# xg's product with W3 ahead of the first pair of V, statistics three pairs ahead, and ScalarE centring pairs 1 and 2 of x

### What does this kernel compute?

```python
def _L0_gnn_ref(input, adj, x, weight, bias):       # input = h; x = xg, 4096 x 256
    support = jnp.concatenate((adj @ input, adj, x), axis=1)
    return support @ weight + bias
# layernorm has no learned scale or shift
h = jnp.maximum(_layernorm(x, axis=-1), 0.0)
return x + _L0_gnn_ref(h, adj, xg, weight, bias)
# = x + adj @ V + xg @ W3 + bias   with   V = h @ W1 + W2
```

### What was edited?

xg's first two blocks and its second half are loaded by ScalarE's queue in three pieces, w3 and w1 by SP's queue, w3 first. TensorE does xg's first half high by W3 ahead of the first transposes, then the rest of xg around the first projection. ScalarE centres pairs 1 and 2 with a negated mean that DVE makes. Statistics and centring run three pairs ahead of the loop, not four. In the first two steps of the loop TensorE does all high products of a chunk, then the next transpose, then all low ones, then the projection; the two extra warm-up matmuls go.

```diff
@@ -186,6 +190,13 @@
+        def centred(eng, s):
+            if s in (1, 2):
+                eng.wait_ge(xcs_ready, s)
+            else:
+                eng.wait_ge(xc_ready, max(s - 1, 1))
         @block.sync
...
@@ -198,11 +209,11 @@
+            sp.dma_start(w3raw, w3).then_inc(w3_loaded, 16)
             load_x(0)
-            sp.dma_start(w3raw, w3).then_inc(w3_loaded, 16)
+            sp.dma_start(w1raw, w1).then_inc(w1_loaded, 16)
             load_x(1)
             load_w2(0)
-            sp.dma_start(raw[:, 0, 2:4], xg[0, :, 2:4]).then_inc(raw_loaded[0], 16)
             load_chunk(1)
...
@@ -311,8 +322,9 @@
         def _(act):
-            act.dma_start(w1raw, w1).then_inc(w1_loaded, 16)
-            act.dma_start(raw[:, 0, 0:2], xg[0, :, 0:2]).then_inc(xg_half_loaded, 16)
+            act.dma_start(raw[:, 0, 0:1], xg[0, :, 0:1]).then_inc(xg0_loaded, 16)
+            act.dma_start(raw[:, 0, 1:2], xg[0, :, 1:2]).then_inc(xg1_loaded, 16)
+            act.dma_start(raw[:, 0, 2:4], xg[0, :, 2:4]).then_inc(raw_loaded[0], 16)
             act.wait_ge(eps_ready, 1)
...
@@ -335,15 +347,15 @@
-            def xg_high(half):
-                b = slice(2 * half, 2 * half + 2)
-                if half == 0:
-                    act.wait_ge(xg_half_loaded, 16)
-                    nc.scalar.activation(aH[:, 0, 0:1], raw[:, 0, 0:1], ACT.Copy).then_inc(xg0H_ready, 1)
-                    b = slice(1, 2)
-                else:
-                    act.wait_ge(raw_loaded[0], 16)
-                nc.scalar.activation(aH[:, 0, b], raw[:, 0, b], ACT.Copy).then_inc(aH_ready, 1)
+            def xg_high(loaded, b, done):
+                act.wait_ge(loaded, 16)
+                nc.scalar.activation(aH[:, 0, b], raw[:, 0, b], ACT.Copy).then_inc(done, 1)
+            def a_high_first():
+                raw_in(act, 1)
+                for b in (slice(A11, A21 + 1, 2), slice(A22, A12 + 1, 2)):
+                    nc.scalar.activation(high_of(1)[:, b], raw_of(1)[:, b], ACT.Copy).then_inc(aH_ready, 1)
...
@@ -373,6 +385,15 @@
+            def centre_pair(s):
+                b = s % 2
+                act.wait_ge(nmean_ready, s)
+                if s >= 2:
+                    act.wait_ge(hT_ready, s - 1)
+                for k in range(2):
+                    last = nc.scalar.activation(xc[:, b, k], X[:, s % XRING, k], ACT.Identity, bias=nmean[:, b, k:k + 1])
+                last.then_inc(xcs_ready, 1)
             def deviation(s):
...
@@ -402,22 +423,24 @@
+            act.wait_ge(w3_loaded, 16)
+            nc.scalar.activation(V[:, :, PAIRS, 0, :], w3raw, ACT.Copy).then_inc(w3H_ready, 1)
+            xg_high(xg0_loaded, slice(0, 1), xg0H_ready)
+            xg_high(xg1_loaded, slice(1, 2), aH_ready)
             act.wait_ge(w1_loaded, 16)
             nc.scalar.activation(w1H[:], w1raw, ACT.Copy).then_inc(w1H_ready, 1)
             deviation(0)
+            xg_high(raw_loaded[0], slice(2, 4), aH_ready)
             h_high_first()
-            act.wait_ge(w3_loaded, 16)
-            nc.scalar.activation(V[:, :, PAIRS, 0, :], w3raw, ACT.Copy).then_inc(w3H_ready, 1)
-            xg_high(0)
-            xg_high(1)
+            centre_pair(1)
             deviation(1)
+            h_high(1)
             v_high(0)
-            h_high(1)
-            a_high(1)
+            a_high_first()
+            centre_pair(2)
             deviation(2)
             h_high(2)
             v_high(1)
-            deviation(3)
             for t in range(PAIRS):
...
@@ -430,8 +453,8 @@
                     t4_high(t - 2)
-                if t + 4 < PAIRS:
-                    deviation(t + 4)
+                if t + 3 < PAIRS:
+                    deviation(t + 3)
             for c in range(PAIRS + 2, CHUNKS):
...
@@ -471,11 +494,9 @@
-            def xg_low(half):
-                b = slice(2 * half, 2 * half + 2)
-                dve.wait_ge(aH_ready, half + 1)
-                nc.vector.tensor_tensor(aL[:, 0, b], raw[:, 0, b], aH[:, 0, b].bitcast(f32), ALU.subtract)\
-                    .then_inc(aL_ready, 1)
+            def xg_low(high, n, b, done):
+                dve.wait_ge(high, n)
+                nc.vector.tensor_tensor(aL[:, 0, b], raw[:, 0, b], aH[:, 0, b].bitcast(f32), ALU.subtract).then_inc(done, 1)
...
@@ -496,6 +517,17 @@
                 nc.vector.tensor_scalar(xc[:, 0, 1], X[:, 0, 1], mv[:, 0, 1, 0:1], None, ALU.subtract).then_inc(xc_ready, 1)
+            def negate_means(s):
+                b = s % 2
+                dve.wait_ge(bn_ready, s + 1)
+                if s >= 2:
+                    dve.wait_ge(rstd_ready, s - 1)
+                for k in range(2):
+                    last = nc.vector.bn_aggr(mv[:, b, k, :], bn[:, b, k, :])
+                last.then_inc(mv_ready, 1)
+                dve.wait_ge(mv_ready, s + 1)
+                nc.vector.tensor_scalar(nmean[:, b], mv[:, b, :, 0], -1.0, None, ALU.mult).then_inc(nmean_ready, 1)
...
@@ -591,45 +623,43 @@
+            dve.wait_ge(w3H_ready, 1)
+            nc.vector.tensor_tensor(V[:, :, PAIRS, 1, :], w3raw, V[:, :, PAIRS, 0, :].bitcast(f32), ALU.subtract)\
+                .then_inc(w3L_ready, 1)
+            xg_low(xg0H_ready, 1, slice(0, 1), xg0L_ready)
             centre_first()
+            xg_low(aH_ready, 1, slice(1, 2), aL_ready)
             dve.wait_ge(w1H_ready, 1)
             nc.vector.tensor_tensor(w1L[:], w1raw, w1H[:].bitcast(f32), ALU.subtract).then_inc(w1L_ready, 1)
             h_low_first()
+            xg_low(aH_ready, 2, slice(2, 4), aL_ready)
             invert(0)
-            dve.wait_ge(w3H_ready, 1)
-            nc.vector.tensor_tensor(V[:, :, PAIRS, 1, :], w3raw, V[:, :, PAIRS, 0, :].bitcast(f32), ALU.subtract)\
-                .then_inc(w3L_ready, 1)
             moments(1)
-            centre(1)
-            xg_low(0)
+            negate_means(1)
             v_full(0)
-            xg_low(1)
             invert(1)
+            h_low(1)
             v_low(0)
-            h_low(1)
             moments(2)
-            centre(2)
+            negate_means(2)
             a_low(1)
             h_low(2)
+            invert(2)
             v_full(1)
-            invert(2)
             moments(3)
             v_low(1)
             centre(3)
-            invert(3)
             for t in range(PAIRS):
-                if t + 4 < PAIRS:
-                    moments(t + 4)
-                if 1 < t + 1 < PAIRS:
-                    if t > 1 and t + 2 < PAIRS:
-                        h_low(t + 2)
+                if t and t + 3 < PAIRS:
+                    moments(t + 3)
+                if t and t + 2 < PAIRS:
+                    h_low(t + 2)
+                if t and t + 1 < PAIRS:
                     v_low(t + 1)
-                if t + 4 < PAIRS:
-                    centre(t + 4)
+                if t and t + 3 < PAIRS:
+                    centre(t + 3)
                 if t < PAIRS - 1:
                     a_low(t + 2)
-                if t == 0:
-                    h_low(3)
                 if t == 0 and 0 in FAST:
...
@@ -638,8 +668,8 @@
                     v_full(t + 2)
-                if t + 4 < PAIRS:
-                    invert(t + 4)
+                if t + 3 < PAIRS:
+                    invert(t + 3)
             for c in range(STEPS, CHUNKS):
...
@@ -704,6 +730,55 @@
                     last.then_inc(summed, 4)
+            def xg_first_high():
+                pe.wait_ge(w3H_ready, 1)
+                for rows in range(2):
+                    pe.wait_ge((xg0H_ready, aH_ready)[rows], 1)
+                    for part in range(2):
+                        if rows == 0 and part == 1:
+                            pe.wait_ge(w3L_ready, 1)
+                        for nh in range(2):
+                            nc.tensor.matmul(acc[:, rows * 2 + nh], of_v(0, 0, nh)[part], high_of(0)[:, block_of(0, 0, rows)],
+                                             start=part == 0, stop=False)
+            def xg_first_low():
+                for rows in range(2):
+                    pe.wait_ge((xg0L_ready, aL_ready)[rows], 1)
+                    for nh in range(2):
+                        low_term(rows * 2 + nh, of_v(0, 0, nh), 0, block_of(0, 0, rows))
+            def xg_second_high():
+                pe.wait_ge(aH_ready, 2)
+                for rows in range(2):
+                    for nh in range(2):
+                        high_terms(rows * 2 + nh, of_v(0, 1, nh), 0, block_of(0, 1, rows))
+            def xg_second_low():
+                pe.wait_ge(aL_ready, 2)
+                for rows in range(2):
+                    for nh in range(2):
+                        last = low_term(rows * 2 + nh, of_v(0, 1, nh), 0, block_of(0, 1, rows))
+                last.then_inc(summed, 4)
+            def all_high(c):
+                g = first_group(c)
+                for kh in range(2):
+                    pe.wait_ge(aH_ready, 2 * g + 1 + kh if c == 1 else 2 * g + 2)
+                    for rows in range(2):
```

(45 more changed lines are left out.)

### What does the profiler show before the change?

One profiled execution on the slowest core, in us unless ns is written; L12 is line 12 of the kernel. 1 busy time (PEld: TensorE's weight loads), 2 busy tenths in 40 slices (PEclk: granted clock), 3 DMA queues, 4 the chain that ended last, 5 costly groups with the idle time before them and its releaser, 6 DMA issues.

```text
span 398.0 us, 4976 instructions
## 1 busy us (share of the span) xinstructions
PE 391.4 (98%) x1833; PEld 325.2 (82%) x1833; DVE 345.2 (87%) x393; ACT 210.9 (53%) x210; POOL 69.3 (17%) x158
## 2 busy tenths in 40 slices
PE   8899999999999999999999999999999999999996
PEld 7788888888888888888888888888888888888885
DVE  4999989888758799999998679999998589999953
ACT  4546463553545657547564556646654544755700
POOL 3539452543600000000021000000030100000030
PEclk9999999999999999999999999999999999999999
DMA  7957665775635996663689984654689974465263
GB/s 255 414 203 280 226 249 198 294 260 186 226 118 171 361 270 255 259 229 146 221 313 262 281 325 156 240 210 135 283 299 279 276 314 172 147 221 213 95 102 110
DMA packets 18009, 92.08 MB, mean 231 GB/s; under 512 B 2064, under 2 KB 2320, under 8 KB 8848
## 3 DMA queue, kind: packets, MB, share of 16 engines
q1 hardware_dynamic: 15264, 80.48, 54.6%
q0 software_dynamic: 2432, 10.49, 11.6%
q10 hardware_dynamic: 288, 0.79, 0.7%
HBM read 84.41 MB, written 9.44 MB: 236 GB/s over the span
## 4 chain that ended last, share of the span: by engine, by line
PE 90%; DVE 6%; DMA 2%; issue 1%; SPq 0%; DVEq 0%
PE acc L661 28%; PE acc L660 28%; PE acc L664 28%; DMA X<-xn 2%; PE acc L805 1%; PE acc L798 1%; PE acc L799 1%; PE acc L780 1%; DVE bn L483 1%; DVE aL L465 1%; DVE vf L542 1%; DVE xc L512 1%; DVE hL L521 1%; DVE aL L477 1%; PE acc L732 0%
## 5 line engine op out<-in xcount | busy, mean ns | idle before, releaser
L660 PE MATMUL acc<-aH,V 128*128 128x512 f32 x428 | 169.0, 395 | 0.2 <-ACT aH L342 0.2
L661 PE MATMUL acc<-aH,V 128*128 128x512 f32 x428 | 167.6, 392 | 0.0
L465 DVE TENSOR_TENSOR aL<-raw,aH 128x2048 fp32r<-128x2048 f32 (+1 forms) x67 | 137.2, 2071 | 11.5 <-ACT aH L328 11.5
L328 ACT ACTIVATE aH<-raw 128x2048 fp32r<-128x2048 f32 (+1 forms) x67 | 116.6, 1742 | 34.2 <-PE acc L664 33.5
L664 PE MATMUL acc<-aL,V 128*128 128x512 f32 x428 | 122.6, 391 | 1.4 <-DVE aL L477 1.4
L664 PEld LDWEIGHTS acc<-aL,V 128*128 128x128 f32 x428 | 80.3, 188 | 19.4 <-DVE aL L477 1.8
L660 PEld LDWEIGHTS acc<-aH,V 128*128 128x128 f32 x428 | 80.4, 188 | 16.9 <-issue 0.3
L661 PEld LDWEIGHTS acc<-aH,V 128*128 128x128 f32 x428 | 80.4, 188 | 16.7
L471 DVE TENSOR_TENSOR aL<-S,aH 128x2048 fp32r<-128x2048 f32 x27 | 61.7, 2287 | 9.6 <-ACT aH L336 9.6
L334 ACT ACTIVATE aH<-S 128x1024 fp32r<-128x1024 f32 x27 | 28.7, 1063 | 65.2 <-PE acc L664 52.5
L454 DVE TENSOR_TENSOR S<-raw 128x1024 f32<-128x1024 f32 x27 | 33.1, 1225 | 2.5
(11 more groups left out here) (90 smaller groups left out, 314.2 us busy)
## 6 DMA issues: line engine op xcount, KB each, us to landing
raw<-adj SPq DMA_DIRECT2D x64, 1024.0 KB, 5.2
X<-xn SPq DMA_DIRECT2D x16, 256.0 KB, 5.4
w2s<-w SPq DMA_DIRECT2D x16, 256.0 KB, 2.7
raw<-xg SPq DMA_DIRECT2D x3, 1024.0 KB, 4.9
out<-res POOLq DMA_DIRECT2D x3, 1024.0 KB, 8.8
out<-res POOLq DMA_DIRECT2D x8, 256.0 KB, 8.6
res<-xt POOLq DMA_DIRECT2D x1, 1024.0 KB, 7.7
res<-S POOLq DMA_DIRECT2D x4, 256.0 KB, 3.8
```

Source lines behind the costliest of these rows:

```text
L328: nc.scalar.activation(high_of(g)[:, 0:blocks], raw_of(c)[:, 0:blocks], ACT.Copy).then_inc(aH_ready, 2)
L465: nc.vector.tensor_tensor(low_of(g)[:, 0:blocks], raw_of(c)[:, 0:blocks], high_of(g)[:, 0:blocks].bitcast(f32), ALU.subtract).then_inc(aL_ ...
L660: nc.tensor.matmul(acc[:, bank], weights[0], high_of(g)[:, b], start=first, stop=False)
L661: return nc.tensor.matmul(acc[:, bank], weights[1], high_of(g)[:, b], start=False, stop=False)
```

### How long did it take before?

| what | us |
|---|---|
| median of 3 runs | 399.66 (399.32 to 400.31) |
| the profiled execution: time, span | 399.8, 398.0 |
| TensorE busy in the span | 391.4 (98%) |
| DVE busy, ScalarE busy | 345.2, 210.9 |
| TensorE in the loop of pass 0: one 128x512 product, step from one to the next | 0.40 long, 0.23 apart |
| a projection (12 products of 256 columns); a transpose of a pair | 1.56; 0.44 |
| low half of xg (DVE, 128x1024) | 1.22 |
| low part of a pair of h; `v_full` (DVE) | 0.68; 0.86 |
| high part of V, of w1 or of w3 (ScalarE, 128x512) | 0.63 |
| high part of a whole chunk (ScalarE, 128x2048) | 1.90 |
| first warm-up matmul; first transpose | 1.54; 5.40 (start) |

### What was expected?

TensorE, without an idle row from 12.28 to 32 us, was taken as the bound, with 2.8 us to gain at best. Chunk 2 starting at 27.2 against 25.69 us loses 1.5 us, never regained: forecast 401.1 us, range 398.6 to 402.6.

### Faster or slower?

The edit cost 1.5% of the run time.

The changed kernel takes 405.29 us (median of 5 runs, 404.99 to 407.56) against 399.72 us before, a ratio of 1.0149 (95% interval 1.0130 to 1.0168): 5.6 us slower where 1.4 us had been forecast, and outside the range.

The account below looks back on a forecast made before the run.

Parts of the forecast that it names:

- xg's first products would start near 5.5 us: Start of the kernel: with w3 and xg loaded first, xg's first eight high products can start near 5.5 us.
- chunk 1 would start near 18.1 us: Chunk 1 on TensorE: starts near 18.1 us with the third transpose still ahead, against 18.31 with it done.
- The ScalarE part of the sum: ScalarE before the first ReLU: w1 near 9.4, its conversion 0.63, xg's second half 1.06, ending near 11.3 us.
- chunk 2 waits for its conversion: v_full(1) behind h_low(2), waiting for a late transpose: chunk 2 ready near 26.8 us, where TensorE alone would be at 25.6.
- nothing else would be lost in the loop: Loop after chunk 2: TensorE stays full, so nothing later gives back the 1.5 us lost; no further loss counted.
- The strongest way to the faster side: Start: xg's second half and w1 land by 8 us, chain shortens 2 us or more, waits vanish; time 398.2 us.
- 2.8 us of possible gain: TensorE before chunk 2: 1.43 us wait, 0.15 ahead of first product, about 1.2 around warm-up and first transposes; at best 2.8.

Follow-up runs that it names:

- second profile: Both kernels run and profiled once more, each unchanged: before 399.14 us, changed 405.43 us.

### Why the forecast had the direction right and the size wrong

**The main cause of the measured outcome is two setbacks of about 3 us each to the work on the first pairs.** One is the new head: with the new loads and xg's early products alone, the kernel took 404.4 us against 399.8, and reached the end of pass 0 3.0 to 3.7 us late. The other is the new order of the first two loop steps with statistics three pairs ahead: alone it took 403.1 us and reached the same point 2.3 to 2.9 us late. Together the loss there is 5.6 us (6.2 in the first profiles), and nothing after 53 us gives it back, because TensorE is idle for only 0.7 us from there to 390 us (first profile). In the times, the parts alone cost 4.6 and 3.3 us, more than the whole, so that they come near it at the end of pass 0 is in part luck and the exact split stays open; the share of ScalarE's centring was not tried alone.

**Step that failed: xg's first products would start near 5.5 us.** They started at 7.66 us (7.54 in a second profile). The forecast put no load time behind this figure. Before, ScalarE began its first conversion at 4.29 us, but it could start on w3, first in its queue, only at 6.37. From 1.5 to 4.5 us the loads moved 159 GB/s on average in the changed kernel and 294 in the kernel before (158 and 306 in the second profiles). Why these loads are slower was not tried.

**Step that failed: chunk 1 would start near 18.1 us.** It started at 20.88 us (19.71 in the second profile, 18.31 and 17.65 before). The ScalarE part of the sum was right: w1 was forecast near 9.4 and converted at 9.51, xg's second half was forecast to end near 11.3 and ended at 11.31. What was left out is TensorE's own queue. Transposes and the first projection stand behind xg's products, which began late and ran at half rate (about 0.44 us from one to the next, not 0.23); the first projection began at 15.45 us, not 6.65 as before. ScalarE had pair 1 centred by 16.43 us (15.84 in the second profile), but its transpose began at 17.81 (16.65), and chunk 1 had to wait for the second projection, 1.8 us, behind that pair's ReLU. The half rate is a large part of this miss: with warm-up products through the wait the eight products took 2.10 us, not 3.75, chunk 1 started at 18.75 us and pass 0 ended 1.0 to 2.1 us earlier. It is not the main cause of the time, as that kernel still took 405.2 us, with 1.0 us of waits for stores in later passes.

**The engines that feed TensorE began on the first pair later, too.** DVE began at 7.03 us, with w3, where it had begun at 4.12 with the statistics of pair 0; ScalarE put w3, two blocks of xg, w1 and xg's second half ahead of the first ReLU, which moved from 6.12 to 11.88 us. The Trainium skill says of this, in PSUM — Partial Sum Buffer, section Engine vs sequencer instructions, that the queues of ScalarE and VectorE are strict first-in first-out; the trace agrees, since ScalarE stands idle 2.64 us for w3 with nothing behind it served. Up to 45 us DVE waited 13.6 us in the changed kernel and 5.2 before. But in the changed kernel the chain of waits runs through TensorE's queue until 25 us and not through DVE; with the new head alone, where TensorE ran at the full rate and DVE still centred pairs 1 and 2, it runs through the load of w1 until 9.56 us, ScalarE and then DVE.

**Step that held: chunk 2 waits for its conversion.** `v_full` of pair 1 stands behind a low part that waits for a transpose behind sixteen products; forecast 1.2 us of wait, measured 1.54. With `v_full` and V's high part moved ahead, that wait vanished and pass 0 ended 2.0 us earlier, 0.6 of it already there before chunk 1. The measured time came down only to 404.9 us; in that run TensorE waited 1.2 us for a store later on.

**Step that failed: nothing else would be lost in the loop.** The forecast put the later steps at nothing, as TensorE stays full. But TensorE also waited 0.87 us at the projection of pair 4 and 0.28 at that of pair 5, and between the transposes of pairs 4 and 6 the changed kernel lost 1.3 us. The new order puts the transpose of pair 3 in the middle of its step (33.68 us) and the old order puts that of pair 4 at the start of the next (37.60). ScalarE's ReLU follows both at once, but DVE's low parts start 6.7 us apart (34.94 and 41.65), because a whole step of DVE's work lies between them. The second wait belongs to the three-pair distance: with four pairs ahead it is gone, and that step takes 7.38 us instead of 7.93.

The strongest way to the faster side, loads landing by 8 us, did not come about: ScalarE could start on w1 only at 9.51 us and on xg's second half, behind it, at 10.25. The 1.43 us wait and the two extra warm-up pieces that the forecast counted in its 2.8 us of possible gain did go, but longer idle times came in their place: 2.35 us ahead of xg's first products and 0.69 ahead of the second projection.

### What carries over to other kernels?

When early work is moved ahead on one engine, write down the new first instruction and the new loads of every engine that feeds it, and follow the next two or three items through each queue, the consumer's own queue included; an order that fills one engine's idle time can start the pacing engine later. Where a new order hands over to an old one, look at the spacing of the shared steps: two requests 3.9 us apart to an engine whose step is 6.7 us long make a wait. And compare kernels at points of equal work: removing one of several waits in line may hardly show in the time.

### What did the runs show of the hardware?

TensorE begins these kernels at half its rate, and a granted clock of 1.00 in the profile does not exclude that. In the changed kernel's first profile the warm-up products ended at 5.32 us, TensorE idled 2.35 us, and the next eight products took 3.75 us, about 0.44 us apart, and four more 1.85 us; at 13.61 us they were 0.23 apart. In the second profile the eight took 3.29 us. The stretch from 8 to 12 us (time, busy of each engine, granted clock, DMA share, GB/s) reads, in the first profile and in the second:

```profile
8.00:12.00 4.00, 4.00 (x13) 3.15 (x12) 3.07 (x9) 2.53 (x5) 0.00 (x0) 1.00 1.03 412
8.00:12.00 4.00, 4.00 (x15) 2.97 (x14) 3.24 (x10) 3.01 (x6) 0.00 (x0) 0.57 1.04 418
```

The two mean different things. In the second profile the trace's clock records say 1.00 from 4.71 us, 0.50, the 1.2 GHz level, from 8.12 us, shortly after an idle time of 2.45 us, and 1.00 again from 11.54. In the first profile the first record stands at 13.38 us, and the 1.00 ahead of it is printed for a stretch without a record. The spacing of the products says that TensorE had not yet reached the full rate there. In the kernel before, where 1.00 is read in every stretch, the first record stands at 6.82 us, and the warm-up products ahead of it are 0.21 us apart; with 18 warm-up products it stands at 6.07 us, and from 6.13 us they are 0.11 apart. Not every idle time brings the rate down: with the new head alone TensorE idled 1.73 us and its products behind that were 0.23 us apart, and after 1.43 us of idle in the kernel before, four products took 1.19 us, the full rate. The Trainium skill, TensorE: Matmul & The Clock Gate, section What's actually happening, has 1.2 GHz as TensorE's idle state and 2.4 GHz as its busy state; the spacing of the products, 0.44 and 0.23 us, agrees with these two levels, and of the changed kernel's two profiles only the second shows the lower one as its granted clock. A reader has to take the rate from the spacing of equal products.
